# Part 3, unit 7: the last projection steps of a cross-attention moved up, a set-up moved back, filling matmuls taken out

**Profile.** One profiled execution on the slowest core, in us unless ns is written; L12 is line 12 of the kernel. 1 busy time (PEld: TensorE's weight loads), 2 busy tenths in 40 slices (PEclk: granted clock), 3 DMA queues, 4 the chain that ended last, 5 costly groups with the idle time before them and its releaser, 6 DMA issues. The chain is left out here.

```text
span 892.5 us, 14751 instructions; the slowest of 8 cores (883.8 to 892.5 us)
## 1 busy us (share of the span) xinstructions
PE 847.5 (95%) x4899; PEld 670.6 (75%) x4926; DVE 623.6 (70%) x1456; ACT 493.1 (55%) x1016; POOL 420.4 (47%) x478
## 2 busy tenths in 40 slices
PE   8979899999999999999999999999999999999997
PEld 6757677777777778777877777778777778777885
DVE  4765688888556888885567888865679788752443
ACT  3454278786342787872427877734277667631411
POOL 2456227776446278764462777644704432310012
PEclk9999999999999999999999999999999999999989
DMA  8616023234011232241102232411122232220820
GB/s 235 213 67 202 17 71 101 77 92 140 19 47 30 77 101 78 71 145 34 48 30 77 78 90 70 132 58 36 43 65 90 89 113 70 49 103 1 250 82 7
DMA packets 42203, 75.83 MB, mean 85 GB/s; under 512 B 4560, under 2 KB 16848, under 8 KB 41104
## 3 DMA queue, kind: packets, MB, share of 16 engines
q1 hardware_dynamic: 42128, 74.89, 27.6%
HBM read 64.26 MB, written 10.62 MB: 84 GB/s over the span
## 5 line engine op out<-in xcount | busy, mean ns | idle before, releaser
L984 DVE TENSOR_TENSOR x_pT_lo<-x_ps_pT,x_pT_hi 128x512 fp32r<-128x512 f32 x256 | 175.6, 688 | 69.4 <-ACT x_pT_hi L807 64.8
L617 PE MATMUL x_ps_s<-x_kT_hi,x_q 128*128 128x512 f32 x512 | 214.2, 422 | 8.6 <-DVE x_max_new L969 5.0
L807 ACT CAST x_pT_hi<-x_ps_pT 128x512 fp32r<-128x512 f32 x256 | 149.7, 585 | 109.2 <-PE x_ps_oT L642 99.6
L630 PE MATMUL x_ps_pT<-all_ident,all_p 128*128 128x128 f32 x1024 | 154.8, 274 | 5.4 <-DVE x_pT_lo L984 5.4
L630 PEld LDWEIGHTS x_ps_pT<-all_ident,all_p 128*128 128x128 f32 x1024 | 125.0, 140 | 43.8 <-DVE x_pT_lo L984 13.6
L792 ACT ACTIVATE all_p<-all_p,x_max_new 128x1024 f32<-128x1024 f32 x128 | 147.5, 1152 | 5.7 <-DVE x_max_new L969 5.7
L617 PEld LDWEIGHTS x_ps_s<-x_kT_hi,x_q 128*128 128x128 f32 x512 | 96.8, 189 | 35.7 <-issue 7.4
L642 PE MATMUL x_ps_oT<-x_pT_hi,x_v_hi 128*128 128x512 f32 x256 | 121.7, 476 | 1.0 <-ACT x_oT L813 1.0
L1161 POOL TENSOR_TENSOR x_tdelta<-x_tscale,x_tabs 128x512 bf16<-128x512 bf16 x48 | 57.9, 1206 | 95.9 <-DVE x_tscale L990 95.5
L969 DVE CUSTOM_DVE_ANT_0 all_p<-x_ps_s,all_mask,x_max_mid 128x512 f32<-128x512 f32 x128 | 94.4, 742 | 11.2 <-PE x_ps_s L617 11.2
L642 PE MATMUL x_ps_oT<-x_pT_lo,x_v_hi 128*128 128x512 f32 x256 | 101.1, 395 | 0.0
(11 more groups left out here) (224 smaller groups left out, 1691.9 us busy)
## 6 DMA issues: line engine op xcount, KB each, us to landing
x_q<-q_dram SPq DMA_DIRECT2D x30, 512.0 KB, 4.5
all_tw<-in_ffn_w SPq DMA_DIRECT2D x48, 256.0 KB, 2.9
x_c_in<-in_context SPq DMA_DIRECT2D x32, 256.0 KB, 3.3
ternary_dram<-x_tr SPq DMA_DIRECT2D x48, 128.0 KB, 3.0
all_p<-in_Wq SPq DMA_DIRECT2D x4, 1024.0 KB, 13.6
q_dram<-x_q SPq DMA_DIRECT2D x8, 512.0 KB, 2.9
all_mask<-in_mask SPq DMA_DIRECT2D x8, 512.0 KB, 7.2
x_c_in<-in_Wo SPq DMA_DIRECT2D x8, 512.0 KB, 3.8
```

The lines of the kernel that those rows point to most:

```text
L617: last = nc.tensor.matmul(ps_s[n % 2][:, :], q[:, unit % 2, a, r * P:(r + 1) * P], b[:, u // QT, c * BANK:(c + 1) * BANK], start=(k == 0), ...
L630: last = nc.tensor.transpose(ps_pT[n % 2][:, r * P:(r + 1) * P], p[:, u % 2, r, e * P:(e + 1) * P], ident[:, :])
L807: nc.scalar.copy(pT_hi[:, n % 2, :], ps_pT[n % 2][:, :]).then_inc(pT_hi_done, 1)
L984: nc.vector.tensor_tensor(pT_lo[:, n % 2, :], ps_pT[n % 2][:, :], f32(pT_hi[:, n % 2, :]), ALU.subtract).then_inc(pT_lo_done, 1)
```

**Timings so far.**

| what | us |
|---|---|
| median of 3 runs (lowest to highest) | 893.57 (890.59 to 894.86) |
| the profiled execution | 894.53 |
| its span, slowest of 8 cores (all: 883.8 to 892.5) | 892.5 |
| PE busy | 847.5 (95%) |
| DVE / ACT / POOL busy | 623.6 / 493.1 / 420.4 |
| 793.5 to 799.0: PE busy of 5.5, granted clock | 5.13, 1.00 |
| 799.0 to 802.5: PE busy of 3.5, granted clock | 3.28, 1.00 |
| 802.5 to 809.0: PE busy of 6.5, granted clock | 6.50, 1.00 |
| 809.0 to 824.0: PE busy of 15.0, granted clock | 14.97, 1.00 |
| 824.0 to 835.0: PE busy of 11.0, granted clock | 8.85, 0.84 |

**Reference program.**

```python
x = x + xattn(layernorm(x), ctx_2048, mask, Wq, bq, Wk, bk, Wv, bv, Wo, qn_w, kn_w)
x = x + attn(layernorm(x), wq, wk, wv, wo, lambdas, subln_w)
x = x + ffn(layernorm(x), w_gate_up, w_proj)      # ternary weights

# xattn: 16 heads of 128, 4 key/value heads, 256 queries and 4096 context rows a batch
scores = jnp.einsum('bshd,behd->bhse', rms(q), rms(k)) * scale + mask
out = jnp.einsum('bhse,behd->bshd', softmax(scores), v).reshape(b, s, NH * HD) @ Wo

# attn: differential attention on the result
lam1 = jnp.exp(jnp.sum(lambda_q1 * lambda_k1)); lam2 = jnp.exp(jnp.sum(lambda_q2 * lambda_k2))
attn = attn1 - (lam1 - lam2 + LAMBDA_INIT) * attn2
```

**Patch.** In unit 7 of part 3, J of unit 6 stands at step 0 instead of 1, and O of unit 6 at step 2 instead of 4. Z of unit 6 is cut in two: Za (the first two of its four row blocks, 6 matmuls) at step 4, Zb (the others, and the signal) at step 5; before, the whole Z stood at step 5 behind 12 filling matmuls. The set-up c0 goes from step 3 to behind q0, n0 from step 7 to step 6, h0 ahead of J of unit 7; the other 32 filling matmuls go. The wait of k0 for the masked queries goes as well; k1 keeps it.

```diff
--- before.py
+++ after.py
@@ -174,7 +174,7 @@
                 order.append(("U", part, u))
             if n + 2 < STEPS:
                 order.append(("H", part, n + 2))
-            if e == ((1 if u == UNITS - 1 else 3) if last else 4) and u >= 1:
+            if e == ((0 if u == UNITS - 1 else 3) if last else 4) and u >= 1:
                 order.append(("J", part, u - 1))
             if e == 6 and u + 1 < UNITS:
                 order.append(("A", part, u + 1))
@@ -184,15 +184,18 @@
             if not last:
                 add(part + 1, early.get(n, ""))
             else:
-                if e == (4 if u == UNITS - 1 else 6) and u >= 1:
+                if e == 6 and 1 <= u < UNITS - 1:
                     order.append(("O", part, u - 1))
-                if e == (5 if u == UNITS - 1 else 7) and u >= 1:
-                    add(part, "b12" if u == UNITS - 1 else "")
+                if e == 7 and 1 <= u < UNITS - 1:
                     order.append(("Z", part, u - 1))
-                add(part, {STEPS - 5: "c0", STEPS - 1: "n0"}.get(n, ""))
+                if u == UNITS - 1:
+                    what = {2: "O", 4: "Za", 5: "Zb"}.get(e)
+                    if what:
+                        order.append((what, part, u - 1))
+                add(part, "n0" if n == STEPS - 2 else "")
                 if n in output_weights:
                     order.append(("P", part, output_weights.index(n)))
-    add(PARTS - 1, "b10 J7 b8 h0 b14 q0 O7 q1 Z7 m0 m1 k0 n1 h1 v0 k1 v1")
+    add(PARTS - 1, "h0 J7 q0 c0 O7 q1 Z7 m0 m1 k0 n1 h1 v0 k1 v1")
     return order
 
 
@@ -662,7 +665,7 @@
                         last = nc.tensor.transpose(ps_turn[:, r * P:(r + 1) * P], o[:, i, r * HD:(r + 1) * HD],
                                                    ident[:, :])
                     last.then_inc(oF_ps, 1)
-                elif what == "Z":
+                elif what in ("Z", "Za", "Zb"):
                     g, t = i // QT, i % QT
                     pe.wait_ge(oF_lo_done, i + 1)
                     pe.wait_ge(w_lo_done, 2 * DC + (g + 1) * GROUP)
@@ -671,19 +674,16 @@
                         pe.wait_ge(ssq_done, PARTS * ET)
                         for waited in v_free:
                             pe.wait_ge(*waited)
-                    for r in range(GROUP):
+                    rows = {"Z": range(GROUP), "Za": range(GROUP // 2), "Zb": range(GROUP // 2, GROUP)}[what]
+                    for r in rows:
                         for k, (a, w) in enumerate(((oF_hi, w_hi), (oF_hi, w_lo), (oF_lo, w_hi))):
                             last = nc.tensor.matmul(ps_y[t][:, :], a[:, r * P:(r + 1) * P], w[g % 2][:, r, :],
                                                     start=(g == 0 and r == 0 and k == 0),
                                                     stop=(g == NKV - 1 and r == GROUP - 1 and k == 2))
-                    last.then_inc(y_ps, 1)
-
-
-                elif what == "b":
-
-                    pe.wait_ge(scored, PARTS * SCORES)
-                    for _ in range(i):
-                        nc.tensor.matmul(ps_s[1][:, 0:P], ident16[:, :], ident16[:, :], start=True, stop=True)
+                    if what != "Za":
+                        last.then_inc(y_ps, 1)
+
+
                 elif what == "h":
                     pe.wait_ge(d_xn_done, i + 1)
                     pe.wait_ge(scored, PARTS * SCORES)
@@ -708,7 +708,8 @@
                     pe.wait_ge(d_xT_done, i + 1)
                     pe.wait_ge(dw_in[1], 16)
                     pe.wait_ge(pT_lo_done, PARTS * STEPS)
-                    pe.wait_ge(d_qm_done, DC)
+                    if i == 1:
+                        pe.wait_ge(d_qm_done, DC)
                     for a in range(DC):
                         for c in range(DC):
                             last = nc.tensor.matmul(d_ps_k[i][:, a * P:(a + 1) * P], dw[1][:, c, a * P:(a + 1) * P],
```

**Estimate beforehand.** TensorE was taken to bound the stretch. Removed filling and waits (1.21 and perhaps 0.57 us), less 0.3 us of new waits, left about 1.5 us: 893.57 - 1.5 = 892.1 us, range 889.8 to 894.7 us.

**Outcome.** About level: a run takes 0.42% more time than it did.

The changed kernel takes 898.36 us (median of 7 runs) against 894.23 us for the kernel before (7 runs beside them), a ratio of 1.0042 with a 95% interval of 1.0025 to 1.006: about 3.8 us slower, and clear of the noise.

A forecast was written before the change was run, and what follows sets the result against it.

The forecast's parts named there:

- TensorE bounds the stretch: Unit 7 and the projections behind it: TensorE is busy almost throughout, so only its non-work time in unit 7 pays.
- The 12 filling matmuls and two waits in unit 7: Ahead of Z of unit 6: filling and the wait behind it, 1.21 us, perhaps another 0.57 us; about 1.5 us net.
- the second wait (0.57 us): TensorE's wait at 790.78 us, ahead of Z of unit 6: perhaps removed, worth 0.57 us.
- the 0.3 us charged for new waits: Unit 7: J and O now follow each other within two steps, so 0.3 us of new waits was charged.
- The chain from the end of unit 6's product with the output weights (Z) to h0: Behind Zb, from VectorE's addition at 797.87 to h0 at 801.11 us: stays, taking 3.24 us.
- The set-up c0 behind q0: VectorE's idle 3.26 us before the split of O7 about covers c0's 1.9 us and some 1.3 us of later joining.
- The wait taken off k0: k0 stood behind Z7 and never waited, so no gain was counted.
- The other 32 filling matmuls: Inside or beside the chain behind Zb: taking them out turns work into idle time and gives nothing.
- A fall of the clock behind the new idle time: TensorE, idle about 2 us before h0, returns slower; 894.7 us with a late split; 0.04 for over 0.5% slower.
- Its price, 1.27 us: Behind the idle 2.14 us at 826.11: 12 matmuls took 4.51 us against 1.08 us for 4 later, 1.27 us too much.

**Why the prediction was wrong.**

The forecast was 892.1 us, 1.5 us less than before and within 0.5%. Measured was 898.36 against 894.23 us, a ratio of 1.0042: slower by 3.8 us, outside the forecast's range (889.8 to 894.7 us) and in the other direction. That it still came out within 0.5% of the kernel before, as forecast with a chance of 0.89, is no merit of the working: a gain of 1.77 us hid part of a loss that the sum had at nothing.

The main cause is TensorE's clock. The change took out the 32 small matmuls that filled the waits behind the last product of cross-attention. TensorE then stood idle for 1.91 us, and on 6 of 8 cores of the profiled execution its granted clock fell to the lower level (1.2 GHz) for some 9 to 12 us of work (an estimate: twice the time lost, as work takes about twice as long there). The stretch from the first turn of the layer norm (h0) to the key projection (k0) took up to 14.20 us instead of 8.25 us. With 32 filling matmuls put back into the new order's waits (28 ahead of h0, 4 ahead of the query projection q0), the rest of the change kept, that stretch took 8.2 us on all cores and the kernel 891.89 us, a ratio to the kernel before of 0.9963 (0.9941 to 0.9986). With only those 32 taken out of the kernel before, it took 898.1 us, 1.005 (1.003 to 1.0069): the loss of the filling alone is about 4.5 us.

Point by point:

- TensorE bounds the stretch, so what counts is its time in unit 7 that is no work: right.
- The 12 filling matmuls and two waits in unit 7 were to bring 1.5 us: right in kind, a little low. Every core was 1.77 us sooner at h0 (14.61 instead of 16.38 us from the last product of the projection before). On the slowest core TensorE had been idle in this stretch for 0.94 us and busy with filling for 0.84 us, 1.78 us in all, and afterwards it was busy throughout. So the second wait (0.57 us) went as well, and the 0.3 us charged for new waits did not show; the ends of matmuls are modelled, so that waits of about 0.1 us can hide in them.
- The chain from the end of unit 6's product with the output weights (Z) to h0 was to keep its length: right, from VectorE's addition to h0 it took 3.24 us before and after.
- The set-up c0 behind q0 was to fit in VectorE's idle time: right. On a core with an undisturbed clock h0 to k0 took 8.25 us, as before.
- The wait taken off k0 was not counted as a gain: right, the matmuls ahead of k0 ran up to its start in the kernel before.
- The other 32 filling matmuls were said to turn "work into idle time" and to give nothing. **This is the step that failed.** It is true that they delayed nothing, but they held the clock up, and that was worth 4.6 to 5.95 us on each of the 6 cores that lost it.
- A fall of the clock behind the new idle time was named, but only as the strongest way to end slower, with 894.7 us, the top of the range; the sum had it at nothing, and only 0.04 was given to a loss of more than 0.5%. Its price, 1.27 us, was read at one place, the start of the last stage, as what 12 matmuls took above three times the 1.08 us of 4 later ones. Cores that kept the clock there took 2.83 us for the 12, so that even at that place the price was 1.7 us (4.51 - 2.83). There the lower clock lasted for about 3.4 us of work (again twice the time lost). Behind the new idle time it lasted about three times as long and cost 4.6 to 5.95 us. The likelihood was mis-sized too: the slowest core had lost its clock behind 2.14 us of idle time, and the new idle stretch was of almost that length. The other cores of the kernel before show that 6 of 8 lost the clock at that place.

Why the slowest core lost more than the mean is also seen. Over the eight cores the account is -1.77 us (order), +3.84 us (clock behind the new idle stretch), -0.78 us (fewer falls ahead of the last stage), 1.3 us in all. The time of the kernel is that of its slowest core, which was here the one that reached h0 last (798.68 us) and also lost the full 5.95 us.

What stays open: why the clock stays low for 9 to 12 us of work in this place and for 3.4 us ahead of the last stage, and what decides which core falls. The idle stretch is the same on all cores to 0.01 us, and the set of cores differs from one execution to the next: the lowest granted clocks over the whole kernel stood on cores 0 and 2 in one run of the changed kernel (0.982, 0.980) and on cores 1 and 7 in another (0.982, 0.981).

**What to carry to other kernels.**

Before taking out matmuls that compute nothing, look at the waits that they fill and ask what the clock does behind an idle stretch of that length elsewhere in the trace, on every core; if it falls on any, count the longer durations of all the work until it is back, not only of the first few matmuls. A filling matmul that ended before its wait did cost nothing here, so the order of the work and the filling can be changed apart: here the new order with filling was 0.4% faster than the kernel before, and without it 0.4% slower. In a program of several cores, a loss that strikes some of them, now these and now those, can count nearly in full, since the slowest sets the time: here 3.2 to 4.8 us on 6 of 8 cores, with the filling alone taken out, cost 4.5 us.

**What the runs showed of the hardware.**

- Idle time of 1.9 us behind a long busy stretch was enough to let TensorE's clock fall to the lower level: in one piece on 6 of 8 cores of the changed kernel, and on 5 of 8 with h0 moved ahead and the 32 filling matmuls taken out of the kernel before. It need not be in one piece: 0.68 + 0.57 + 0.68 us with short work between them did it on 6 of 8 in the old order and on 7 of 8 in the new one.
- The loss comes in steps: from h0 to k0 a core took 8.25, 11.4, 12.8 to 13.0 or 14.2 us in all six profiled executions, and nothing between. The Trainium skill, "TensorE: Matmul & The Clock Gate", section "What's actually happening", says that the moment of a change hangs on where the work falls in a cycle of the hardware's own that does not begin with the kernel. The runs fit that, as cores with the same idle time to 0.01 us fell at different matmuls (at h0 in one, inside q0 in another) or not at all, but none of them measures that cycle.
- Filling of 128-column bfloat16 matmuls, 28 of them in 1.74 us and 4 in 0.39 us further on, held the clock: h0 to k0 took 8.23 to 8.26 us on all 8 cores.
- The falls at the two places are not independent. Ahead of the last stage TensorE is idle for 2.1 us in every kernel. Over the six profiled executions, all 5 cores that had lost the full 5.95 us behind h0 fell again there, and none of the 19 that had lost 3.2 to 4.8 us did. Of the cores that had lost nothing, 10 of 16 fell there in the two kernels with filling ahead of h0, and 1 of 8 in the four without. What links the two was not tested.
